# Graph network kernel: the narrow one-hots of the counting stage made on GpSimd, the wide ones on VectorE

### What is the reference?

```python
x = _layernorm(x + _L0_gnn_ref(x, edge_attr_16, ..., src, dst), axis=-1)

def _gin_conv(x, src, dst, eps, wa, ba, wb, bb, n_nodes):
    agg = jax.ops.segment_sum(x[src], dst, num_segments=n_nodes)
    h = (1.0 + eps) * x + agg
    return jax.nn.relu(h @ wa + ba) @ wb + bb
h = jax.nn.relu(_gin_conv(x, src, dst, eps1, w1a, b1a, w1b, b1b, n))
h = _gin_conv(h, src, dst, eps2, w2a, b2a, w2b, b2b, n)
x = _layernorm(x + jax.nn.log_softmax(h, axis=1), axis=-1)
```

### What was edited?

GpSimd makes `hot_lo` for all units, in an unrolled program behind its two iotas, with the same wait for `hot_used` and a semaphore of its own, `low_ready`. VectorE makes `hot_key` only. TensorE waits for both semaphores before a product.

```diff
+        low_ready = sem("low_ready")
...
             pool.iota(iota_lo[:, :], [[1, P]], base=0, channel_multiplier=0, allow_small_or_imprecise_dtypes=True).then_inc(iotas_ready, 1)
+            pool.wait_ge(iotas_ready, 2)
+            pool.wait_ge(zero_ready, 1)
+
+            for r in range(RT):
+                for q in range(EU):
+                    ge(pool, hot_used, EU * (r - 1) + q + 1)
+                    pool.tensor_scalar(hot_lo[:, q, :], iota_lo[:, :], lo_s[:, q, r:r + 1], None, ALU.is_equal).then_inc(low_ready, 1)
...
                         for q in range(EU):
                             pe.wait_ge(hot_ready, EU * r + q + 1)
+                            pe.wait_ge(low_ready, EU * r + q + 1)
                             pe.matmul(bank[b % 4][:, 0:CW], hot_lo[:, q, :], hot_key[:, q, :], start=False, stop=False).then_inc(hot_used, 1)
...
             for r in range(RT):
                 for q in range(EU):
                     ge(dve, hot_used, EU * (r - 1) + q + 1)
-                    dve.tensor_scalar(hot_lo[:, q, :], iota_lo[:, :], lo_s[:, q, r:r + 1], None, ALU.is_equal)
                     dve.tensor_scalar(hot_key[:, q, :], iota_key[:, :], key_s[:, q, r:r + 1], None,
                                       ALU.is_equal).then_inc(hot_ready, 1)
```

### What does the profiler show before the change?

How to read it: one execution, slowest core, us unless ns; L and a number is a source line. 1 busy time by engine, 2 the same in 40 slices (tenths; PEclk the granted TensorE clock), 3 DMA queues, 4 the chain that set the end, 5 groups by cost and what they waited for, 6 DMA issues and landing times.

```text
span 3021.0 us, 33003 instructions
## 1 busy us (share of the span) xinstructions
PE 2003.0 (66%) x6500; PEld 798.4 (26%) x6501; DVE 2399.9 (79%) x4773; ACT 757.9 (25%) x1167; POOL 1191.9 (39%) x1017
## 2 busy tenths in 40 slices
PE   0001678887887888776678820466629888787797
PEld 0000233333333333332233300222202222222243
DVE  3543899999899999985669969888889988887800
ACT  2211233333333333332223300233300111111212
POOL 4847677777777777765545500000000000000000
PEclk9999999999999999997889965799969999898988
DMA  3334333333333333322211110466610000000000
GB/s 127 135 115 151 55 64 62 64 72 62 63 63 67 61 62 72 63 52 48 46 49 53 58 68 0 135 183 182 185 26 4 1 1 0 0 0 0 0 1 3
DMA packets 198156, 185.25 MB, mean 61 GB/s; under 512 B 142594, under 2 KB 155729, under 8 KB 196938
## 3 DMA queue, kind: packets, MB, share of 16 engines
q1 hardware_dynamic: 156454, 110.06, 14.0%
q0 software_dynamic: 36816, 41.66, 7.7%
q10 hardware_dynamic: 4832, 33.00, 2.7%
HBM read 107.19 MB, written 78.14 MB: 61 GB/s over the span
## 4 chain that ended last, share of the span: by engine, by line
PE 25%; POOL 22%; issue 19%; DMA 16%; DVE 14%; DVEq 2%; ACT 1%; SPq 1%; ACTq 0%; POOLq 0%
POOL h_stage L528 19%; PE quad L785 13%; DMA md<-group_sums 4%; PE quad L823 3%; DMA edge_rows<-h_stage 2%; POOL blk_f L574 2%; PE bank L686 2%; DVE mt L1308 2%; PE bank L753 2%; DMA blk_f<-edge_rows,est_i 2%; DMA h_stage<-in_x,src_ring 2%; DVE em L1236 2%; PE quad L781 1%; DMA wf<-in_L_gnn_b_msg 1%; PE quad L786 1%
## 5 line engine op out<-in xcount | busy, mean ns | idle before, releaser
L528 POOL DMA_INDIRECT h_stage<-in_x,src_ring x784 | 902.8, 1152 | 239.0 <-issue 234.1
L686 PE MATMUL bank<-em,identf 128*128 128x512 f32 x1776 | 917.5, 620 | 89.7 <-ACT spb L929 89.0
L1236 DVE TENSOR_TENSOR em<-quad,blk_f 128x1024 f32<-128x1024 f32 x444 | 526.6, 1217 | 144.6 <-PE quad L676 93.8
L785 PE MATMUL quad<-hot_key,hot_lo 128*128 128x500 bf16 x1260 | 460.5, 401 | 31.3 <-DVE hot_key L1406 1.3
L1406 DVE TENSOR_SCALAR hot_key<-iota_key,key_s 128x500 bf16<-128x500 f16 x1260 | 437.0, 347 | 0.0
L686 PEld LDWEIGHTS bank<-em,identf 128*128 128x128 f32 x1776 | 322.1, 196 | 352.5 <-issue 252.8
L1405 DVE TENSOR_SCALAR hot_lo<-iota_lo,lo_s 128x128 bf16<-128x128 f16 x1260 | 315.6, 250 | 75.9 <-PE quad L785 75.3
L676 PE MATMUL quad<-wst,eft 100*128 100x512 bf16 x888 | 271.8, 411 | 36.3 <-DVE em L1236 36.0
L918 ACT ACTIVATE em<-em 128x1024 f32<-128x1024 f32 x222 | 231.3, 1055 | 158.8 <-DVE em L1281 152.1
L1244 DVE TENSOR_TENSOR em<-em 128x1024 f32<-128x1024 f32 x222 | 270.3, 1218 | 0.0
L1281 DVE TENSOR_TENSOR em<-em,spb 128x1024 f32<-128x1024 f32 x222 | 261.2, 1218 | 0.0
(11 more groups left out here) (265 smaller groups left out, 1801.1 us busy)
## 6 DMA issues: line engine op xcount, KB each, us to landing
md<-group_sums SPq DMA_DIRECT2D x136, 384.0 KB, 3.1
group_sums<-spb SPq DMA_DIRECT2D x111, 384.0 KB
edge_rows<-rows_f ACTq DMA_DIRECT2D x8, 3222.7 KB
h_stage<-in_x,src_ring POOLq DMA_INDIRECT x784
ef_in<-in_edge_attr ACTq DMA_DIRECT2D x8, 781.2 KB
edge_rows<-h_stage SPq DMA_DIRECT2D x97, 64.0 KB, 4.3
fence<-fence_d SPq DMA_DIRECT2D x1, 3840.2 KB, 11.6
blk_f<-edge_rows,est_i POOLq DMA_INDIRECT x97, 3.6
```

Source lines behind the costliest of these rows:

```text
L528: pool.indirect_dma_start(h_stage[:, k, j, :], None, x, bass.IndirectOffsetOnAxis(ap=src_ring[:, c % 2, n % HCH, j:j + 1], axis=0)).then_i ...
L686: mm = pe.matmul(bank[5][:, :], identf[:, :], em[:, b, j, :, :, :].rearrange("p i a o -> p (i a o)"), start=(j == 0), stop=(j == G - 1))
L785: pe.matmul(bank[b % 4][:, 0:CW], hot_lo[:, q, :], hot_key[:, q, :], start=False, stop=False).then_inc(hot_used, 1)
L1236: dve.tensor_tensor(em[:, b, 2 * q:2 * q + 2, :, :, :].rearrange("p j i a o -> p j i (a o)"), quad[:, 2 * q % 4:2 * q % 4 + 2, :].rearrang ...
```

### How fast was the old version?

| what | value |
|---|---|
| median of 3 runs | 3019.33 us (3015.91 to 3021.27) |
| the profiled execution, its own time | 3022.87 us |
| its span in the profile | 3021.0 us |
| granted TensorE clock, mean | 0.913 |
| VectorE busy | 2399.9 us (79%) |
| TensorE busy (matmul) | 2003.0 us (66%) |
| GpSimd busy | 1191.9 us (39%), nothing in the last 16 of 40 slices but single instructions |
| ScalarE busy | 757.9 us (25%) |
| L785, products of one-hots, 128x500 | x1260, 460.5 us busy, mean 401 ns |
| L781 and L786, products with zeros, 128x500 | x160 each, 63.6 and 62.7 us busy |
| L823, products with the counts, 128x512 mostly | x200, 47.9 us busy |

### Faster or slower?

Slower: a run takes 10.2% more time than it did.

The changed kernel took 3324.25 us (median of 4 runs, 3320.34 to 3331.45) against 3017.62 us before in the same comparison: ratio 1.1022, 95% interval 1.0993 to 1.1051, 307 us slower. The forecast was 3115 us, in a range of 2905 to 3250.

What follows compares the result with a forecast made beforehand. The prediction took GpSimd, held up by VectorE, to bound the counting stage: 1260 x 0.50 = 630 us plus 75 us of TensorE hold-ups gives 705 us, 96 us over 609, so about 3115 us, range 2905 to 3250.

Steps and rivals of the forecast that it cites:

- VectorE bounds the counting stage before: One-hot stage, about 609 us: VectorE starts a pair every 0.42 us, so 1260 pairs take 530 us.
- its slot for the narrow one-hot, 0.16 us: VectorE in the counting stage: the change takes 0.16 us per unit off it, leaving 330 us.
- GpSimd sets the pace after the change: Counting stage after the change: GpSimd decides, with VectorE at 330 us and TensorE's 1580 matmuls at about 380 us.
- GpSimd needs about 0.29 us for a 128x128 instruction: GpSimd's narrow one-hots: about 0.29 us each, or 370 us in all, if nothing hinders it.
- The two instructions of a unit largely run one after the other: GpSimd's and VectorE's one-hots: 0.26 + 0.29 = 0.55 us a unit without overlap, about 0.50 if the starts overlap.
- the hindrance: GpSimd beside VectorE: waits for its fast copy-like instructions, read from a 0.85 us iota ending 0.15 us after a cast.
- The sum: Counting stage: 1260 x 0.50 = 630 us plus 75 us gives 705 us, 96 us more than 609.
- The 75 us of waits while TensorE is held up: Counting stage, between groups of windows: buffers full while TensorE is held up, 75 us as before the change.
- behind the stage: The kernel after the counting stage: nothing later changes.
- The direction, slower: Whole kernel: slower by over 0.2%, chance 0.64; faster by over 0.2% had 0.32.
- The fast case that was set against the forecast: Counting stage: GpSimd seldom delayed, about 0.33 us a unit, stage 491 us, kernel about 2900 us; no separate chance given.

### Why the direction was right and the size wrong

The main cause of the slowdown is the price of GpSimd's own instruction. A unit is 128 edges, for which one narrow one-hot (128 columns) and one wide one (500 columns) are made. The narrow comparison keeps GpSimd 0.581 us a unit with nothing beside it, and the pair of comparisons on VectorE that it was to relieve had taken 0.42 us. With VectorE's wide one-hots left out of all rounds but the first, the kernel still took 3223.73 us against 3020.34 before, 203 us of the 307 lost. The other 100 us or so (3324.25 less 3223.73) came with VectorE at work beside it: GpSimd's pace went from 0.581 to 0.670 us. 1260 units at 0.670 and 77.7 us of waits for TensorE are 922 us, where the stage had taken 609.

Point by point:

- VectorE bounds the counting stage before, and its slot for the narrow one-hot, 0.16 us, is what the change removes: right. With the narrow one-hots made by neither engine after the first round, the stage fell to 495 us and the kernel to 2910.66 us. A GpSimd without a price would have gained about that, 110 us.
- GpSimd sets the pace after the change: right. VectorE then sat idle for 463.5 us, mostly waiting for TensorE, which waited for GpSimd.
- GpSimd needs about 0.29 us for a 128x128 instruction: wrong, and this is the step that failed. The price was taken from a select of the same shape in the setup (292 ns). With VectorE silent the comparison measured 633 ns a piece and 0.581 us of pace, twice that. Halving the columns took the pace to 0.414 us, so that on a straight line about 0.25 us go with the instruction and 0.33 with the columns. A number in place of the operand per partition took its busy time to 0.504 us a unit, and the same type for input and output made no difference beyond that (526 against 529 ns). What else sets the comparison apart from the select stays open.
- The two instructions of a unit largely run one after the other, because GpSimd waits for VectorE: wrong in size, and it hid a part of the first error. The forecast added 0.21 us a unit to GpSimd's own 0.29; 0.089 was measured on top of 0.581. Had VectorE's slot of 0.26 us stood in full behind GpSimd's 0.581, the pace would have been 0.84 us and the time about 3540 us (3324 + 1260 x 0.17). Most of VectorE's work did run under GpSimd's. The forecast read the hindrance from an iota of 0.85 us beside a cast; no run shows whether that iota was held up.
- The sum: 0.50 us a unit was forecast, 0.670 came. 1260 x 0.17 = 214 us, against the 209 us by which 3115 us missed 3324. The 75 us of waits while TensorE is held up were right (77.7), and behind the stage only 3 us moved.
- The direction, slower, came out right by luck: two errors made up for each other. With 0.29 us for the instruction and the measured 0.089 on top, the pace would have been 0.38 us, the stage about 553 us in place of 609, and the kernel faster, at about 2963 us (an estimate from these numbers). The hindrance that was put too high stood in for a part of the price that was put too low.

The fast case that was set against the forecast, 0.33 us a unit and 2900 us, needed a GpSimd nearly twice as fast as it is; even with VectorE silent the kernel took 3224.

That the two engines do get in each other's way is seen in the durations. GpSimd's instruction took 646 ns where VectorE's began 150 to 200 ns after it, 846 where it began 350 to 400 ns after it, and never over 723 ns with VectorE silent. With the wide one-hots made twice GpSimd was no slower (0.659 us a unit), but VectorE's second instruction took 446 ns in place of 347. So the cost went with where the starts fell, and not with the amount of VectorE's work. Which resource they collide on was not isolated, nor how much of the 0.089 us is the exchange of semaphores.

The Trainium skill, "SBUF — State Buffer", section "Who interferes with whom", says that GpSimd and VectorE in its fast modes take one pair of ports as an exclusive lock and that the loser blocks for the whole instruction. The longer instructions on either side agree that they collide; a block for the whole of the other's instruction is not what the trace shows. Where VectorE's instruction began 150 to 200 ns into GpSimd's of 646 ns, it took 351 ns, as against 347 with GpSimd silent, and GpSimd's pace rose by 0.089 us on 0.581. No run shows whether VectorE's comparison runs in one of those fast modes. The Trainium skill, "GPSIMD Engine Reference", section "4.1 Engine selection", advises VectorE for elementwise work on a tile and has GpSimd at roughly line rate with one input; the first agrees with this case, and the second does not: 2.6 ns a column and 0.25 us an instruction here, together 0.58 us, against 0.16 us for VectorE's slot of 128 columns.

### What carries over to other kernels?

Before work goes to an idle engine, price it there by the same operation, with the same kind of operands; an instruction of the same shape but another operation was off by a factor of two. An engine with nothing to do helps only if its own time for a unit is below the pace of the engine it relieves: here 0.58 us stood against 0.42. How much a collision adds is best read from a run in which one of the two is silent.

### What did the hardware show that was not expected?

- GpSimd's comparison of 128 columns kept it 0.58 us: about 2.6 ns a column and 0.25 us an instruction, by two widths. The operand per partition made up 0.08 us of the 0.58.
- The collision of GpSimd and VectorE changed with the phase: 646 to 846 ns for the same instruction of GpSimd, 350 to 467 ns for the same one of VectorE, and twice the work on VectorE cost GpSimd nothing more (0.659 us a unit against 0.670).
